# Five products of constants around the last fold of each layer of a two-layer graph network

## What was changed

In the last block of each layer, TensorE gets three more products ahead of the last fold and two behind it. Their operands are constants in SBUF (`w3`, the parts of the edge weights, in bf16), and they write into PSUM bank 0, where nobody reads the result. The last group itself is summed in bank 1. No wait is added or taken away.

```diff
         w3 = sb("w3", [P, CHUNKS + AHEAD * GC, 3], bf16)
+        w3_flat = w3[:, :, :].rearrange("p c a -> p (c a)")
...
             with pe.If(flag == 1):
                 for l in range(2):
+                    def keep_busy(n, bank):
+
+                        for _ in range(n):
+                            nc.tensor.matmul(ps[:, bank, :], w3_flat[:, 0:P], w3_flat[:, 0:D], start=True, stop=True)
+
                     def add_up(bl, q):
...
                             if loops_here and not ends:
                                 loops_first(bl - 1)
+                        if last:
+                            keep_busy(3, (GB - 2) % 2)
                         fold_up(2 * i + 1, GB - 1)
+                        if last:
+                            keep_busy(2, (GB - 2) % 2)
```

## What the kernel has to compute

```python
h = jnp.maximum(_layernorm(x, axis=-1), 0.0)
x = x + segment_sum((h @ W0)[src] * edge_weight[:, None], dst)
h = jnp.maximum(_layernorm(x, axis=-1), 0.0)
x = x + relu(segment_sum((h @ W1)[src] * edge_weight[:, None], dst) + b) + h
```

## Baseline

| what | value |
|---|---|
| measured time, median of 3 runs | 2161.17 us (2160.83 to 2164.91) |
| the profiled execution | 2157.44 us |
| its span | 2155.8 us |
| TensorE matmul busy | 1766.2 us, 82% |
| GpSimd busy | 1597.1 us, 74% |
| VectorE busy | 1015.8 us, 47% |
| ScalarE busy | 522.1 us, 24% |
| weight products (L843), 752 instructions | 362.0 us busy, 626 ns each |
| folds (L886), 3200 instructions | 455.8 us busy, 298 ns each |
| sums of gathered rows (L868), 3200 instructions | 930.6 us busy, 427 ns each |

### Profiler output for the unedited kernel

One profiled execution on the slowest core, in us unless ns is written; L12 is line 12 of the kernel. 1 busy time (PEld: TensorE's weight loads), 2 busy tenths in 40 slices (PEclk: granted clock), 3 DMA queues, 4 the chain that ended last, 5 costly groups with the idle time before them and its releaser, 6 DMA issues.

```text
span 2155.8 us, 32113 instructions
## 1 busy us (share of the span) xinstructions
PE 1766.2 (82%) x8238; PEld 1021.1 (47%) x8238; DVE 1015.8 (47%) x3261; ACT 522.1 (24%) x850; POOL 1597.1 (74%) x1683
## 2 busy tenths in 40 slices
PE   0168899899899899889886888878888888888887
PEld 0034555555555555555553444444444444544444
DVE  8765656555555555555552333333333233333333
ACT  5624222232233232323221111111111111111111
POOL 7777777777777777777756777777777777777775
PEclk9999989899899899999997888888898898888989
DMA  7688888888888888888866777777777777777775
GB/s 267 232 257 246 259 258 268 259 265 260 260 265 256 261 262 261 262 259 260 264 201 198 230 239 230 240 239 229 239 239 239 230 240 238 230 239 239 231 239 172
DMA packets 188082, 525.94 MB, mean 244 GB/s; under 512 B 32107, under 2 KB 34501, under 8 KB 188053
## 3 DMA queue, kind: packets, MB, share of 16 engines
q0 software_dynamic: 128000, 419.53, 64.9%
q1 hardware_dynamic: 60053, 106.08, 13.9%
HBM read 474.26 MB, written 51.20 MB: 244 GB/s over the span
## 4 chain that ended last, share of the span: by engine, by line
POOL 31%; PE 24%; issue 22%; DMA 14%; DVE 5%; ACT 1%; DVEq 1%; POOLq 0%; SPq 0%; ACTq 0%
POOL rows L586 31%; DMA rows<-h_dram,idx_now 14%; PE ps L868 11%; PE ps L843 6%; PE ps L886 6%; DVE stats L1000 1%; PE ps L905 1%; ACT wmat L650 1%; DVE scratch L1248 0%; DVE aggT L1325 0%; PE ps L896 0%; DVEq L1345 0%; DVE rows L1126 0%; ACT scratch L650 0%; DVE scratch L1018 0%
## 5 line engine op out<-in xcount | busy, mean ns | idle before, releaser
L586 POOL DMA_INDIRECT rows<-h_dram,idx_now x1600 | 1518.4, 949 | 514.1 <-issue 478.2
L868 PE MATMUL ps<-rows,scratch 128*128 128x512 f16 x3200 | 930.6, 427 | 257.3 <-DMA rows<-h_dram,idx_now 253.8
L868 PEld LDWEIGHTS ps<-rows,scratch 128*128 128x128 bf16 x3200 | 311.8, 110 | 764.8 <-DMA rows<-h_dram,idx_now 414.2
L761 ACT ACTIVATE scratch<-ps 128x512 f32<-128x512 f32 x400 | 237.7, 595 | 1183.8 <-PE ps L868 1182.7
L886 PEld LDWEIGHTS ps<-fold,scratch 128*128 128x128 f32 x3200 | 476.7, 217 | 85.5 <-issue 24.5
L1248 DVE SCALAR_TENSOR_TENSOR scratch<-ps,relT,w 128x126 bf16<-128x126 f32 x1612 | 448.5, 341 | 81.8 <-issue 43.6
L886 PE MATMUL ps<-fold,scratch 128*128 128x42 f32 x3200 | 455.8, 298 | 18.8 <-DVE aggT L1325 16.4
L1325 DVE TENSOR_TENSOR aggT<-aggT,ps 128x168 f32 x400 | 131.1, 328 | 591.6 <-PE ps L886 591.3
L843 PE MATMUL ps<-wmat,scratch 128*128 128x512 f32 x752 | 362.0, 626 | 0.0
L843 PEld LDWEIGHTS ps<-wmat,scratch 128*128 128x128 f32 x752 | 142.2, 200 | 144.7 <-issue 144.7
L1226 DVE TENSOR_TENSOR ps<-ps,scratch 128x512 f32<-128x512 f32 x49 | 34.3, 699 | 164.1 <-PE ps L843 164.1
(11 more groups left out here) (115 smaller groups left out, 700.1 us busy)
## 6 DMA issues: line engine op xcount, KB each, us to landing
rows<-h_dram,idx_now POOLq DMA_INDIRECT x1600, 3.8
scratch<-in_x_dram SPq DMA_DIRECT2D x24, 512.0 KB, 4.3
h_dram<-scratch SPq DMA_DIRECT2D x24, 512.0 KB, 3.0
scratch<-in_x_dram SPq DMA_DIRECT2D x48, 256.0 KB, 5.1
xl<-in_x_dram SPq DMA_DIRECT2D x48, 256.0 KB
h_dram<-scratch SPq DMA_DIRECT2D x48, 256.0 KB
y_dram<-scratch SPq DMA_DIRECT2D x48, 256.0 KB
scratch<-y_dram SPq DMA_DIRECT2D x48, 256.0 KB, 4.8
```

The source lines that it names most:

```text
L586: pool.indirect_dma_start(out=rows[:, k, :], out_offset=None, in_=h_dram[l][:, :], in_offset=bass.IndirectOffsetOnAxis(ap=idx_now[:, m, k: ...
L761: act.activation(agg[:, q % 2, :], ps[:, q % 2, :], ACT.Copy).then_inc(s_evac, 1)
L868: last = nc.tensor.matmul(ps[:, q % 2, :], hot3[:, q, c, :], rows[:, q * GC + c, part_ * D:(part_ + 1) * D], start=(c == 0 and part_ == 0) ...
```

## On the chip

Run time stayed within half a per cent, down by 0.18%.

The changed kernel takes 2159.47 us (median of 20 runs, 2155.7 to 2164.8), the kernel before, run beside it, 2163.3 us (20 runs, 2157.7 to 2166.95). The ratio is 0.9982 with a 95% interval of 0.9974 to 0.9990: 3.9 us less, between 2.2 and 5.6 us.

A forecast was written before the change was run, and what follows sets the result against it. The prediction took each layer's last weight product, on the chain of waits and slowed by a falling clock, as the bound. It summed 2161.2 - 3.4 (clock held) + 0.1 (added products) = 2157.9 us, range 2154.5 to 2162.0 us.

The forecast's parts named there:

- The product before was slow by its clock, which was halved on the way, and it sits on the path: Each layer's last weight product takes 5.40 us against 3.70 us one tile earlier, at mean clock 0.68, on the path.
- The five products fit the waits and cost 0 to 0.1 us: Around each layer's last fold, three products need 0.71 us and two 0.47 us; their cost on the path is 0 to 0.1 us.
- They keep the clock up in both layers: The added products hold the clock through each layer's last weight product, gaining 1.70 us a layer, 3.4 us in all.
- All five are one measure: Three products ahead of each layer's last fold and two behind it were credited together with 1.70 us a layer.
- The strongest way to a slower kernel: Clock falls earlier despite the five products, which overrun the waits by some 1.9 us over both layers: 2163 us.
- The time: Whole kernel: 2157.9 us, from 2161.2 us before the change, with 2154.5 to 2162.0 us as the range.
- A change within 0.2%: Whole kernel's time stays within 0.2% of the kernel before: chance 0.61.

## Looking back

### Why the prediction was right

**The main cause.** The gain is the clock of one weight product in each layer. TensorE multiplies the last node tile by the weights behind two short waits. In the kernel before this product takes 5.40 us at a mean granted clock of 0.68, in the changed kernel 3.70 us at 1.00, in both layers: 2 x 1.70 = 3.4 us. The measured ratio of 0.9982 (0.9974 to 0.9990) is 3.9 us, between 2.2 and 5.6, and a second set of runs gave 0.9991 (0.9982 to 1.0001), which by itself doesn't rule out no change. It is the work in the waits that does it: with the same five products cut from 512 to 16 columns both weight products took 5.40 us again and the ratio was 0.9997 (0.9987 to 1.0007). Over all traces of whole kernels 8 of 8 such products took 5.40 us without wide products in the waits (two of them with narrow ones), and 8 of 8 took 3.70 us with wide ones.

What the clock did under the slow product shows in finer windows of the kernel before, over layer 0's product from 1125.13 to 1130.53 us (stretch, busy PE, PEld, DVE, ACT, POOL, granted clock, DMA share, GB/s):

```profile
1125.00:1126.00 1.00, 0.87 (x2) 0.60 (x3) 0.07 (x1) 0.00 (x0) 0.00 (x0) 0.85 0.97 377
1126.00:1127.00 1.00, 1.00 (x2) 0.34 (x1) 0.00 (x0) 0.00 (x0) 0.00 (x0) 0.50 0.03 10
...
1129.00:1130.00 1.00, 1.00 (x4) 0.42 (x2) 0.00 (x0) 0.00 (x0) 0.00 (x0) 0.95 0.00 0
1130.00:1131.00 1.00, 0.53 (x2) 0.00 (x0) 0.43 (x1) 0.00 (x0) 0.00 (x0) 1.00 0.00 0
```

The clock fell to half soon after the product's start and was back at 1.00 before its end, with TensorE busy all the while. In layer 1 it did the same (0.64, 0.50, 0.50, 0.65 and 1.00 over the five microseconds from 2146 us). In both layers the whole stretch at half clock lies inside the product, and both products lose the same 1.70 us.

The Trainium skill, in TensorE: Matmul & The Clock Gate, Part 1: The HAM clock gate, says that the engine's clock is gated by how busy it has been, with 1.2 and 2.4 GHz as the two states. The traces agree: no window here needs a third level, and with wide products in the waits the clock stayed at 1.00 over a product that was at 0.68 on average without them.

**Step by step.**

- *The product before was slow by its clock, which was halved on the way, and it sits on the path.* Right, but for what the 0.68 was made of: the clock didn't stay down to the product's end, it fell and came back within it, as the windows above show. With the clock held it takes what the same shape took one tile earlier in the old trace, 3.70 us. In layer 0, 8.24 us pass from its end to the first gather of layer 1, in the old trace and in the new one; from the start of the last fold to that gather it is 15.25 us before (1123.52 to 1138.77) and 13.54 us after (1130.14 to 1143.68), 1.71 us less. In layer 1, from the start of the last fold to the end of VectorE's last instruction, it is 8.46 us before (2144.11 to 2152.57) and 6.77 us after (2153.14 to 2159.91), 1.69 us less.
- *The five products fit the waits and cost 0 to 0.1 us.* Right, at the low end. The sum had 0.71 us for three and 0.47 us for two; the records show 0.81 us (where all three are recorded) and 0.61 us from first start to last end, but each group starts before the records ahead of it have ended, and the next instruction starts on time. The fold still starts about 0.05 us after ScalarE's copy, and the product follows the fold's start by 1.60 or 1.61 us with and without the two.
- *They keep the clock up in both layers.* Right, and more surely than it was argued: the forecast gave no reason why five should be enough. In a kernel that repeats this sequence 96 times, the slow product came up in 12 of 24 with empty waits, in none of 56 with products of 512 columns, and in 9 of 16 with 16 columns.
- *All five are one measure.* The forecast added their effects up and didn't ask which matter. Either side of the fold does it alone: both weight products took 3.70 us with only the three ahead and with only the two behind.
- *The strongest way to a slower kernel, the clock falling in spite of them.* It wasn't seen in any of the 8 ends of whole kernels with wide products.
- *The time.* 2157.9 us was forecast, from 2161.2 us for the kernel before as measured with 3 runs; with 20 runs that was 2163.3 us. So the ratio is the better judge: 0.9985 was implied (2157.9 / 2161.2), and 0.9982 and 0.9991 were measured in the two sets. A change within 0.2% was taken as the likeliest, and so it came, though the first interval reaches to 0.26% less.

**Why the two traces seem to say the opposite.** The profiled span grew from 2155.8 to 2163.3 us, by 7.5 us. Cut at three marks that both traces have, it adds up: up to the last fold of layer 0 +6.62 us (1123.52 to 1130.14), from there to the first gather of layer 1 -1.71 us, from there to the last fold of layer 1 +4.12 us (1005.34 to 1009.46), from there to the end -1.53 us (11.69 to 10.16). The added products act in the second and the fourth part. In the third, 2.98 of the 4.12 us are the weight product one tile before the last of layer 1, which took 3.70 us in the old trace and 6.68 us in the new one. It varies in both kinds of kernel: 3.70, 5.46, 5.75 and 5.87 us in the four traces without wide products at the layers' ends, 3.70, 6.68, 6.70 and 6.75 us in the four with them. So few can't tell whether the change, by shifting what follows, makes this product slower at times. The 3.9 us from 20 runs each include whatever that costs. The rest is within the scatter of single executions, whose times range from 2155.7 to 2164.8 us for the changed kernel alone.

### What to carry to other kernels

Where one long product on the path follows a chain of short waits, look at the granted clock over the product: a mean between the levels says that it changed under way, and windows of a microsecond say when it fell and when it came back. Products on constants into a bank that nobody reads, short enough to end before the wait does, can hold the clock, and they can be judged by the product's duration in a few traces even where the gain (0.18%) takes 20 runs to see in the time. One trace isn't enough: with empty waits the repeated sequence gave the fast product in 12 of 24. Give them columns: 512 wide held the clock, 16 wide did not (9 of 16 slow).

### What was not expected of the hardware

- The code alone doesn't decide the fall. Without products in the waits, equal repeats gave either 3.70 or 5.40 us, in streaks (once five slow in a row, then three fast), and never anything between. The start times of the slow and the fast products, laid over one fixed period, fall into two separate parts of it, so the moment seems to decide, not a fresh draw each time; no run tested it.
- The clock fell without any long wait: in a slow one of these repeats TensorE was busy for 3.22 of the 4.33 us before the product, with no wait over 0.69 us, was granted 1.00 all that time, and then had 0.68 over the product itself.
- More is at stake elsewhere in the kernel: the weight product one tile earlier in layer 1 took 3.70 us in the old trace, 6.68 us in the new one, and 5.46 us in another execution of the old kernel. That is up to 2.98 us, against 1.70 us at each of the two ends that the change reached.
